# First-layer node products interleaved with the adjacency build, with the attention epilogue on GpSimd and ScalarE

## What was changed

The node product of a tile is issued on TensorE ahead of the counts of one of the 35 rounds, 20 rounds having one tile each. VectorE does a tile's second part behind that round's one-hots. Attention's output moves from AT's place to the place of Yp, where each tile of it is overwritten by the first part of the node product. GpSimd subtracts the mean and multiplies by gamma, ScalarE scales by the reciprocal deviation, GpSimd adds the tile to X. ScalarE copies the `Wf` half of the product from PSUM to SBUF, and GpSimd adds it to X. The counts' four banks are now 2 to 5. The hunk that only names two new semaphores is left out.

```diff
--- before.py
+++ after.py
@@ -140,7 +140,8 @@
 
         wqkv = early(KH * 3 * D).rearrange("p (k n) -> p k n", k=KH)
         wout = early(KH * D).rearrange("p (k n) -> p k n", k=KH)
-        gam = early(D)
+        gam = tmp[:, 1, 0:D]
+        added = tmp[:, 0, :].rearrange("p (b n) -> p b n", b=2)
         bfb = early(D)
         kmax = early(D)
         kmaxb = early(D)
@@ -159,7 +160,7 @@
         qT = early(2 * D).rearrange("p (b k n) -> p b k n", b=2, k=KH)
         qmx = early(2 * 3 * HEADS).rearrange("p (b s h) -> p b s h", b=2, s=3)
         xn = early(2 * D).rearrange("p (b n) -> p b n", b=2)
-        att = kraw
+        att = yp32[:, 0:NT * D].rearrange("p (t n) -> p t n", t=NT)
 
 
         cut2 = [0]
@@ -281,6 +282,10 @@
 
 
         NC = len(CHUNKS)
+
+        def tiles_ahead(n):
+
+            return [t for t in range(NT) if n % SU == 0 and t * (NU // SU) // NT == n // SU]
 
         def degree_bank(c):
             return ps[(4 + c) % 8]
@@ -439,8 +444,27 @@
             pool.wait_ge(S["mixvec_loaded"], 32)
             pool.wait_ge(S["xn_ready"], NT)
             for t in range(NT):
-                ins = nc.gpsimd.tensor_tensor(X[:, t, :], X[:, t, :], bfb, ALU.add)
-            ins.then_inc(S["bf_added"], 1)
+                nc.gpsimd.tensor_tensor(X[:, t, :], X[:, t, :], bfb, ALU.add).then_inc(S["bf_added"], 1)
+
+            for t in range(NT):
+                pool.wait_ge(S["att_stats"], t + 1)
+                nc.gpsimd.tensor_scalar(att[:, t, :], att[:, t, :], stat[:, t, 0:1], None, ALU.subtract) \
+                    .then_inc(S["att_n"], 1)
+                pool.wait_ge(S["att_n"], 2 * t + 1)
+                nc.gpsimd.tensor_tensor(att[:, t, :], att[:, t, :], gam, ALU.mult).then_inc(S["att_n"], 1)
+            def add_attention(t):
+                pool.wait_ge(S["att_scaled"], t + 1)
+                pool.wait_ge(S["bf_added"], t + 1)
+                nc.gpsimd.tensor_tensor(X[:, t, :], X[:, t, :], att[:, t, :], ALU.add).then_inc(S["att_added"], 1)
+
+            add_attention(0)
+            add_attention(1)
+            for t in range(NT):
+                pool.wait_ge(S["cat_copied"], t + 1)
+                pool.wait_ge(S["att_added"], t + 1)
+                nc.gpsimd.tensor_tensor(X[:, t, :], X[:, t, :], added[:, t % 2], ALU.add).then_inc(S["cat_added"], 1)
+                if t + 2 < NT:
+                    add_attention(t + 2)
 
 
             nc.gpsimd.iota(gen_iota[:, :], [[1, CW]], base=0, channel_multiplier=0) \
@@ -543,23 +567,41 @@
             act.wait_ge(S["att_stats"], NT + 1)
             nc.scalar.activation(rstd[:, :], mean[:, :], ACT.Sqrt).then_inc(S["att_std"], 1)
 
+            def first_part(l, t):
+                n = l * NT + t
+                act.wait_ge(S["y_done"], n + 1)
+                if l == 0:
+                    act.wait_ge(S["att_added"], t + 1)
+                nc.scalar.activation(Yp[:, t, 0, :], ps[t % 2][:, 0:D], ACT.Identity, scale=scale_f[:, l, 0:1]) \
+                    .then_inc(S["y_hi"], 1)
+
+            def scale_attention(t):
+                act.wait_ge(S["att_n"], 2 * t + 2)
+                nc.scalar.activation(att[:, t, :], att[:, t, :], ACT.Identity, scale=rstd[:, t:t + 1]) \
+                    .then_inc(S["att_scaled"], 1)
+
+            act.wait_ge(S["scale_ready"], 1)
+            act.wait_ge(S["att_rstd"], 1)
+            scale_attention(0)
+            scale_attention(1)
+            for n in range(NU):
+                for t in tiles_ahead(n):
+                    first_part(0, t)
+                    if t >= 2:
+                        act.wait_ge(S["cat_added"], t - 1)
+                    nc.scalar.copy(added[:, t % 2], ps[t % 2][:, D:2 * D]).then_inc(S["cat_copied"], 1)
+                    if t + 2 < NT:
+                        scale_attention(t + 2)
+                act.wait_ge(S["counts_done"], n + 1)
+                nc.scalar.copy(AT[:, :, n * UG * G:(n + 1) * UG * G].rearrange("p s (g d) -> p s g d", d=G),
+                               ps[2 + n % 4][:, 0:UG * US].rearrange("p (g s d) -> p s g d", g=UG, s=NT)) \
+                    .then_inc(S["counts_stored"], 1)
+
             def first_parts(l):
 
                 act.wait_ge(S["scale_ready"], l + 1)
                 for t in range(NT):
-                    n = l * NT + t
-                    act.wait_ge(S["y_done"], n + 1)
-                    nc.scalar.activation(Yp[:, t, 0, :], ps[t % 2][:, 0:D], ACT.Identity,
-                                         scale=scale_f[:, l, 0:1]).then_inc(S["y_hi"], 1)
-
-            first_parts(0)
-
-
-            for n in range(NU):
-                act.wait_ge(S["counts_done"], n + 1)
-                nc.scalar.copy(AT[:, :, n * UG * G:(n + 1) * UG * G].rearrange("p s (g d) -> p s g d", d=G),
-                               ps[n % 4][:, 0:UG * US].rearrange("p (g s d) -> p s g d", g=UG, s=NT)) \
-                    .then_inc(S["counts_stored"], 1)
+                    first_part(l, t)
 
 
             for l in range(LAYERS):
@@ -874,8 +916,6 @@
             nc.vector.tensor_scalar(mean[:, :], stat[:, :, 1], EPS, None, ALU.add).then_inc(S["att_stats"], 1)
             dve.wait_ge(S["att_std"], 1)
             nc.vector.reciprocal(rstd[:, :], rstd[:, :]).then_inc(S["att_rstd"], 1)
-            dve.wait_ge(S["att_rstd"], 1)
-            dve.wait_ge(S["bf_added"], 1)
 
             def second_part(l, t):
 
@@ -883,14 +923,16 @@
                 if l < LAYERS:
 
                     dve.wait_ge(S["y_hi"], n + 1)
+                    if l == 0:
+                        dve.wait_ge(S["cat_copied"], n + 1)
                     nc.vector.scalar_tensor_tensor(out=Yp[:, t, 1, :], in0=ps[t % 2][:, 0:D],
                                                    scalar=scale_f[:, l, 0:1], in1=Yp[:, t, 0, :],
                                                    op0=ALU.mult, op1=ALU.subtract).then_inc(S["y_lo"], 1)
                 else:
                     dve.wait_ge(S["y_done"], n + 1)
-                dve.wait_ge(S["att_added"], t + 1 if l == 0 else NT)
-                if l > 0:
-                    dve.wait_ge(S["cat_added"], n + 1 - NT)
+                if l == 0:
+                    return
+                dve.wait_ge(S["cat_added"], n + 1 - NT)
                 nc.vector.tensor_tensor(X[:, t, :], X[:, t, :], ps[t % 2][:, D:2 * D], ALU.add) \
                     .then_inc(S["cat_added"], 1)
                 if l == LAYERS:
@@ -902,19 +944,7 @@
                     dve.wait_ge(S["x2_bn"], t + 1)
                     nc.vector.bn_aggr(stat[:, t, :], bn6[:, t % 2, :]).then_inc(S["x2_stat"], 1)
 
-            for t in range(NT + 1):
-                if t < NT:
-                    nc.vector.scalar_tensor_tensor(out=att[:, t, :], in0=att[:, t, :], scalar=stat[:, t, 0:1],
-                                                   in1=gam, op0=ALU.subtract, op1=ALU.mult) \
-                        .then_inc(S["att_n"], 1)
-                if t:
-                    dve.wait_ge(S["att_n"], t)
-                    nc.vector.scalar_tensor_tensor(out=X[:, t - 1, :], in0=att[:, t - 1, :],
-                                                   scalar=rstd[:, t - 1:t], in1=X[:, t - 1, :],
-                                                   op0=ALU.mult, op1=ALU.add).then_inc(S["att_added"], 1)
-                    second_part(0, t - 1)
-
-
+            dve.wait_ge(S["bf_added"], NT)
             def halves(ap, count):
                 return ap.rearrange("p (n o) -> p n o", o=2).unsqueeze(1).to_broadcast([P, BG, count, 2])
 
@@ -928,6 +958,8 @@
                                             halves(iota[:, :], w // 2),
                                             pair[:, g_, :].unsqueeze(2).to_broadcast([P, BG, w // 2, 2]),
                                             ALU.is_equal).then_inc(S["hot_ready"], 1)
+                for t in tiles_ahead(n * SU):
+                    second_part(0, t)
 
 
             dve.wait_ge(S["counts_done"], NU - SU)
@@ -1002,6 +1034,8 @@
                         dve.wait_ge(S["h_done"], m * KH)
                     else:
                         dve.wait_ge(S["y_lo"], (l + 1) * NT)
+                    if m == 0:
+                        dve.wait_ge(S["cat_added"], NT)
                     for k in range(KH):
                         nc.vector.scalar_tensor_tensor(
                             out=tmp[:, k, 0:w], in0=ps[(2 if c % 2 == 0 else 6) + k][:, 0:w],
@@ -1253,27 +1287,38 @@
                                                start=(k == 0), stop=(k == KH - 1))
                     ins.then_inc(S["att_done"], 1)
 
-            def y_tiles(l):
+            def node_weights(l):
 
                 if l < LAYERS:
                     pe.wait_ge(S["wcat_loaded", l], 16)
                 pe.wait_ge(S["wf_loaded", l], 16)
                 if l < LAYERS:
                     pe.wait_ge(S["scale_ready"], l + 1)
+
+            def y_tile(l, t):
+
+                n = l * NT + t
+                if l and t * P % CW == 0:
```

(36 more changed lines are left out.)

## The program it belongs to

```python
xn = layernorm(x)
h = xn; xs = [h]
for W, b in ((W0, b0), (W1, b1), (W2, b2)):
    m = concat([h[dst], h[src] - h[dst]]) @ W + b          # per edge
    h = relu(segment_sum(m, dst) / max(count(dst), 1)); xs.append(h)
gnn = concat(xs) @ Wf + bf
q, k, v = split(xn @ Wqkv, 3)                              # 8 heads of 32
q = softmax(q, features) * 32 ** -0.5; k = softmax(k, nodes)
att = layernorm((q @ (k.T @ v)) @ Wout) * gamma
x = x + gnn + att
z = layernorm(x); h = c = 0
for t in range(2500):                                      # over the nodes in turn
    i, g, o = sigmoid(z[t] @ U_i + b_i + h @ V_i), tanh(z[t] @ U_c + b_c + h @ V_c), sigmoid(z[t] @ U_o + b_o + h @ V_o)
    c = h * c + i * g; h = o * tanh(c)
x = x + all h
```

## The kernel as it stood

| what | value |
|---|---|
| median of 3 runs | 1369.8 us (1366.16 to 1371.81) |
| profiled execution's own time | 1371.74 us |
| its span | 1370.1 us |
| PE busy | 1188.6 us (87%) |
| DVE busy | 828.0 us (60%) |
| ACT busy | 411.7 us (30%) |
| POOL busy | 25.5 us (2%) |

### One profiled run, no edit

One profiled execution on the slowest core, in us unless ns is written; L12 is line 12 of the kernel. 1 busy time (PEld: TensorE's weight loads), 2 busy tenths in 40 slices (PEclk: granted clock), 3 DMA queues, 4 the chain that ended last, 5 costly groups with the idle time before them and its releaser, 6 DMA issues.

```text
span 1370.1 us, 40256 instructions
## 1 busy us (share of the span) xinstructions
PE 1188.6 (87%) x14495; PEld 813.7 (59%) x14495; DVE 828.0 (60%) x2694; ACT 411.7 (30%) x1673; POOL 25.5 (2%) x47
## 2 busy tenths in 40 slices
PE   4878796689999999999988888799978999788885
PEld 2446544554444444444556666688877878677774
DVE  5567789974332333221567666777776666666665
ACT  2223335720011001100035444333333333333331
POOL 1023000000000000000000000000000000000000
PEclk9988996579999999999989988555555555555555
DMA  6000000000000000000010000000000000000002
GB/s 199 1 1 1 1 0 16 1 1 1 0 8 8 0 0 0 0 0 0 0 47 1 0 0 1 3 0 0 0 2 2 0 0 0 2 1 0 0 0 77
DMA packets 14754, 12.96 MB, mean 9 GB/s; under 512 B 2168, under 2 KB 14428, under 8 KB 14684
## 3 DMA queue, kind: packets, MB, share of 16 engines
q1 hardware_dynamic: 14684, 11.99, 2.9%
HBM read 9.43 MB, written 2.56 MB: 9 GB/s over the span
## 4 chain that ended last, share of the span: by engine, by line
PE 48%; DVE 31%; ACT 13%; issue 7%; DVEq 1%; DMA 0%; ACTq 0%
PE bank L1352 19%; PE bank L1167 9%; DVE Yp L1078 8%; DVE Yp L1089 7%; PE bank L1439 6%; DVE rz L927 5%; ACT Yp L608 5%; ACT Yp L603 4%; PE bank L1398 4%; PE bank L1372 4%; ACT Yp L601 3%; PE bank L1252 1%; PE bank L1416 1%; DVE AT L1048 1%; DVE AT L818 1%
## 5 line engine op out<-in xcount | busy, mean ns | idle before, releaser
L1352 PE MATMUL bank<-AT,Yp 128*128 (+2 forms) x1200 | 258.0, 376 | 2.4 <-DVE Yp L886 2.4
L1439 PE MATMUL bank<-Yp,rz 128*128 128x32 f16 x3744 | 154.9, 187 | 81.8 <-DVE Yp L1089 55.7
L1425 PE MATMUL bank<-Yp,rz 128*128 (+1 forms) x2880 | 204.6, 190 | 0.1
L1352 PEld LDWEIGHTS bank<-AT,Yp 128*128 (+1 forms) x1200 | 117.4, 98 | 144.3 <-issue 10.5
L1416 PE MATMUL bank<-AT,ident_h 128*128 (+1 forms) x1878 | 199.9, 225 | 1.1 <-DVE AT L1048 1.1
L1425 PE MATMUL bank<-Yp,Wd 128*128 (+1 forms) x2880 | 200.0, 188 | 0.0
L1439 PEld LDWEIGHTS bank<-Yp,rz 128*128 128x128 f16 x3744 | 125.3, 103 | 125.6 <-DVE Yp L1089 86.8
L1078 DVE TENSOR_TENSOR_SCAN Yp<-Yp 128x128 f32<-128x128 f32 x312 | 132.4, 424 | 106.1 <-ACT Yp L603 102.4
L1425 PEld LDWEIGHTS bank<-Yp,rz 128*128 128x128 f16 x2880 | 177.9, 104 | 7.4 <-issue 0.2
L1425 PEld LDWEIGHTS bank<-Yp,Wd 128*128 128x128 f16 x2880 | 181.2, 106 | 0.0
L1416 PEld LDWEIGHTS bank<-AT,ident_h 128*128 128x128 f16 x1878 | 147.6, 105 | 19.1 <-DVE AT L1048 1.5
(11 more groups left out here) (195 smaller groups left out, 1294.4 us busy)
## 6 DMA issues: line engine op xcount, KB each, us to landing
out<-X SPq DMA_DIRECT2D x4, 512.0 KB
X<-in_x SPq DMA_DIRECT2D x3, 640.0 KB, 6.1
Wcat<-in_L_gnn_Wf SPq DMA_DIRECT2D x4, 256.0 KB, 4.2
AT<-in_L_mix_Wqkv SPq DMA_DIRECT2D x1, 768.0 KB, 8.4
Wcat<-in_L_gnn_W SPq DMA_DIRECT2D x3, 256.0 KB, 5.1
Wd<-in_L_gnn_W SPq DMA_DIRECT2D x3, 256.0 KB, 5.7
AT<-in_src SPq DMA_DIRECT2D x1, 640.0 KB
AT<-in_dst SPq DMA_DIRECT2D x1, 640.0 KB
```

Source lines behind the costliest of these rows:

```text
L1352: ins = nc.tensor.matmul(ps[base + k][:, 0:w], lhs, rhs, start=start and part == 0, stop=stop and part == 1)
L1425: ins = nc.tensor.matmul(bank[:, o:o + CH], w[:, k, col(b)], rows_h[:, k, ds(row, 1), first:first + CH] .rearrange("p t c -> p (t c)"), st ...
L1439: ins = nc.tensor.matmul(bank[:, o:o + CH], Vhi[:, k, col(b)], chunks(new_h[u % 2], 1, shift)[:, k], start=False, stop=k == KH - 1, skip_g ...
```

## Forecast, written ahead of the run

VectorE's waits for late-issued products, mostly at low clock, were taken to bound the stretch: 130 to 135 us in place of 107.8, plus 5 for GpSimd, less 2 for an earlier start, giving 1398 us, range 1372 to 1425.

## On the chip

Run time went up by 2.2%.

| | before | after |
|---|---|---|
| median of 6 runs | 1370.8 us | 1398.78 us (1396.04 to 1403.65) |
| span of the profiled execution | 1370.1 us | 1396.6 us |
| DVE busy | 828.0 us | 817.4 us |
| POOL busy | 25.5 us | 103.5 us |

The ratio estimated from the runs is 1.0218, with a 95% interval of 1.0197 to 1.024 (the two medians alone give 1.020): the kernel became 28 us slower, although VectorE has less to do. In the kernel after, the one-hots are L957, the node products L1201, the counts L1360, the high and low parts L575 and L928, the copy of the Wf half L592, and GpSimd's additions to X L458 (attention) and L465 (Wf).

A forecast was written before the change was run, and what follows sets the result against it.

The forecast's parts named there:

- The sign and the total: Whole kernel: 1398 us; slower by over 0.5% 0.76, within 0.5% 0.14, faster by over 0.5% 0.10.
- joined stretch: Node products, attention epilogue and one-hot rounds run together: 130 to 135 us in place of 107.8.
- earlier start: Start of the stretch of products and one-hots: comes sooner, 2 us won.
- GpSimd's part: One-hots beside GpSimd's additions: one collision of 0.3 to 0.4 us for most of 20 tiles, 5 us.
- The turn of two rounds: Second part to second part, tiles two rounds apart: 6.3 us at full clock, 8.4 at half, 15 such tiles.
- Mostly low clock: TensorE in the interleaved stretch: gaps keep the granted clock mostly low, giving 130 to 135 us.
- the waits that the forecast named: VectorE before second parts: counts, product, two copies and second part outlast its own one-hots, which cover only 2.09 us.
- What was hidden: Three of four VectorE operations per tile leave, about 24 us in all, most of it hidden behind TensorE.
- The other side of the forecast: Stretch at full TensorE clock, VectorE the bound: 100 us with GpSimd's adds, kernel 1362 us; faster by over 0.5% 0.10.

The follow-up runs named there:

- the four experiments: Edits of the kernel after: second part one round later, 1357.63 us; GpSimd's additions cut to one column, 1384.43; both, 1342.47; all products first, epilogue left, 1375.29.

## Afterwards

### Why the prediction was right, and where its terms were off

**The cause.** The change made the kernel slower, 1398.78 us in place of 1370.8, because VectorE stands idle for 39.2 us in front of its second parts (the low part that it takes from each tile's node product). A tile's product is issued behind the counts of the round before, and VectorE's use of it directly behind one round's one-hots. Where a tile comes two rounds behind the last, as 14 of the 20 do (the first tile waits as well), these one-hots take 2.1 us, and the way through counts (0.8 to 1.4 us), product (1.8 to 3.6 us) and ScalarE's two copies (0.8 us) is longer. With the second part put one round later and nothing else changed, the wait was 0.7 us and the kernel took 1357.63 us, 41 us less, and faster than before the change.

**The sign and the total.** The forecast was 1398 us: 130 to 135 us for the joined stretch of products and one-hots in place of 107.8, 5 us more for GpSimd and 2 us won by an earlier start. The stretch measured 134.3 us with GpSimd's part already in it. It began at 174.34 us, and the products and epilogue before the change at 176.57; but the four experiments, with the same code ahead of it, began it between 172.93 and 176.10 us, so that a gain of 2 us is not shown.

**The turn of two rounds.** The time from one second part to the next was forecast as 6.3 us at full clock and 8.4 at half for tiles two rounds apart, and as 2.8 and 4.8 for tiles in adjacent rounds. The forecast counted 15 of the long turns; there are 14, and the first tile's wait is the fifteenth. In the kernel after it repeats with 6.81, 3.18, 9.1 and 8.2 us for four tiles and seven rounds, 27.3 us. Five such groups are 137 us, against the 134.3 us measured, whose first and last turns are shorter. The turn of 6.81 us, with the shorter counts and product, is 0.5 us and that of 9.1 us, with the longer ones, 0.7 us over its forecast; the one-hots beside GpSimd add 0.7 us to each.

**The clock, a step that missed.** "Mostly low clock" was expected, from the 0.50 of the one-hot rounds before. The granted clock over the stretch was 0.81, though TensorE was busy for only 78.95 of 135 us, 58%, where it had been busy for 68% of 20 us of one-hot rounds at 0.50. With all products put ahead of the counts again it was 0.50 in the one-hot rounds as before. With the second part moved one round later it was 0.93, with GpSimd's additions cut to one column too it was 0.98. A stretch paced by TensorE at half clock, which would take 117 us even without the waits, was never reached: with the waits gone the stretch took 95.7 us.

**GpSimd, a term that was mis-sized.** The forecast gave its collisions 5 us, as one short collision for most of 20 tiles. There are two additions for every tile, and the two one-hot operations behind a second part were both held up, by 0.17 and 0.53 us: the one-hots took 91.2 us (35 x 1.622 + 35 x 0.985) in place of 78.6 (35 x 1.348 + 35 x 0.897), 12.6 us more. With both additions cut to one column of 256 the kernel took 1384.43 us, 14.4 us less, and the stretch 120.5 us (173.25 to 293.70). So the stretch without GpSimd's part, forecast as 130 to 135 us with mostly low clock, was some 10 to 15 us too long, and GpSimd's part some 9 us too short. That the total came out within 1 us is luck: the two errors nearly cancelled. The sign is not, since the waits that the forecast named are there and carry the loss.

**What was hidden.** The 24 us of VectorE work that the change takes out of a tile's path gave nothing by themselves. The forecast had most of them hidden behind TensorE. VectorE's busy time fell by only 10.6 us in the whole kernel, since the slower one-hots used up half. With all products ahead of the counts again and the epilogue left on GpSimd and ScalarE, the kernel took 1375.29 us, no better than before the change.

**The other side of the forecast.** The forecast named 1362 us for the case in which TensorE holds full clock and the waits vanish. By its own turns the waits would not have vanished, as it put the stretch at 109 us at full clock. What brings that case about is not the clock but the distance between a product and its use: with the second part one round later the kernel took 1357.63 us, and then the clock rose as well.

**Still open.** How much of the 39.2 us would be left at full clock was not measured by itself. The waits of single tiles are 1.46 us in the turns in which counts and product are short (0.82 and 1.81 us) and 2.87 and 3.79 us in most others. VectorE waits in the short turns too, so the clock makes the wait longer and does not cause it. If all 15 waits were 1.46 us, 22 us of waiting would be left in place of 39.2, and the kernel would take some 1381 us, still more than before (an estimate from these waits). Nor is it shown why the clock came back where it did.

### What to carry to other kernels

When work is interleaved into a loop of three engines, count for each wait what the consumer has to do between releasing the producer's work and using its result, and compare it with the whole way, the producer's earlier queue included: here 2.1 us of one-hots stood against 3.5 to 5.9 us. One round of distance more, in one line and with no work left out, was worth 41 us and turned a loss of 2.2% into a gain of 0.8%. Work that is handed to GpSimd was not free here, while VectorE ran operations with two SBUF inputs on the path: 40 additions cost 14 us. The Trainium skill, TensorE: Matmul & The Clock Gate, section "Step-by-step: what each phase is for", says that matmuls stay in program order and only weight loads are pulled ahead. The trace agrees: the product, whose inputs had long been ready, started at 248.09 us, when the counts that stood ahead of it ended.

### What the runs showed of the hardware

- GpSimd slowed only some of VectorE's work. In the attention stage its subtractions and multiplications ran all along (15.16 of 25 us busy from 125 to 150 us), and the period of a tile stayed at 2.55 us; VectorE's normalizing multiply there, which has two SBUF inputs, took 406 to 425 ns in 20 tiles, and the two engines did not meet on it. A subtraction of VectorE in the same stage, with one input in PSUM and one in SBUF, ran at 157.84 us beside a subtraction of GpSimd (157.38 to 158.30 us) and took 0.41 us, as in the kernel before, where GpSimd was idle.
- An addition of one column took 0.19 us where it stood alone, yet 0.65 us on average for attention's 20, and 0.97 us where one met a one-hot operation, and the one-hots kept their 1356 and 898 ns. So what cost VectorE time was the length of GpSimd's 40 turns and not their number.
- The granted clock was 0.50 in one-hot rounds alone with TensorE busy 68%, 0.81 in the interleaved stretch with 58%, and 0.93 with the waits gone and 72% busy (69.03 of 96 us).
